# Layer 1 attention: the softmax weights turned by block transposes of VectorE and an exchange through memory instead of by TensorE

### What does this kernel compute?

```python
def _L1_attn_ref(x, wq, wk, wv, wo):
    H, KV, HD, HID = (32, 8, 128, 512)
    B, T, _ = x.shape
    q = (x @ wq).reshape(B, T, H, HD).transpose(0, 2, 1, 3)
    k = (x @ wk).reshape(B, T, KV, HD).transpose(0, 2, 1, 3)
    v = (x @ wv).reshape(B, T, KV, HD).transpose(0, 2, 1, 3)
    cos, sin = _rope_cos_sin(T)
    q = q * cos + _rotate_half(q) * sin
    k = k * cos + _rotate_half(k) * sin
    k, v = jnp.repeat(k, H // KV, axis=1), jnp.repeat(v, H // KV, axis=1)
    scores = jnp.einsum('bhtd,bhsd->bhts', q, k) * (1.0 / np.sqrt(HD))
    scores = jnp.where(jnp.tril(jnp.ones((T, T), dtype=bool)), scores, -jnp.inf)
    att = jax.nn.softmax(scores, axis=-1)
    out = jnp.einsum('bhts,bhsd->bhtd', att, v)
    return out.transpose(0, 2, 1, 3).reshape(B, T, H * HD) @ wo

x = _layernorm(x + _L0_attn_ref(x, ...)); x = _layernorm(x + _L0_ffn_ref(x, ...))
x = _layernorm(x + _L1_attn_ref(x, ...)); x = _layernorm(x + _L1_ffn_ref(x, ...))
```

### Which lines change?

For all steps but the last, the weights are no longer turned by TensorE. VectorE transposes each 32x32 block of `p` into `blocks` (`blocks_turned`), one DMA writes `blocks` to a DRAM tensor, and four DMAs read it back into `pT`, so that each block lands on the partitions it belongs to. The high and low halves are then made from SBUF (`blocks_high`, `blocks_low`), and the products of the values read `pT` in runs of 32 columns. The values are computed one step later (n-2), the rows one step later too (n-3), and V has two buffers. The loads of the next group's weights are issued between the exchanges. `blocks` shares its place with the first FFN weights, which are loaded after the last exchange. The last step still uses TensorE's transposes.

```diff
+        V = (tuple(turned_q[:, i * S:(i + 1) * S].rearrange("p (t d) -> p t d", t=TT) for i in range(2)),
+             tuple(q[0][:, 2 * i:2 * i + 2, 0:P] for i in range(2)))
...
+        BL, NB = 32, 3 * HG
+        p_sent = blocks.rearrange("p (s c q) -> p c s q", s=P // BL, c=NB)
+        p_lines = p_blocks.rearrange("(a s) (b r) -> b s a r", s=BL, b=P // BL)
+        pT_by_block = tuple(t[:].rearrange("p (a c q) -> p c a q", a=P // BL, c=NB) for t in pT)
...
         def _(sp):
+            def blocks_out(m):
+                sp.wait_ge(p_turned, 3 * m + 3)
+                if m > 0:
+                    sp.wait_ge(pT_in, 64 * m)
+                sp.dma_start(p_blocks, blocks).then_inc(p_out, 16)
+            def blocks_in(m):
+                sp.wait_ge(p_out, 16 * m + 16)
+                if m > 0:
+                    sp.wait_ge(o_done, 2 * m)
+                for i in range(P // BL):
+                    dst = pT[1][i * BL:(i + 1) * BL, :].bitcast(F32).rearrange("p (a r) -> p a r", a=P // BL)
+                    sp.dma_start(dst, p_lines[i]).then_inc(pT_in, 16)
...
+            for m in range(STEPS - 1):
+                blocks_out(m)
+                blocks_in(m)
+                if m % B == 2 and m // B + 1 < G:
+                    load_qkv(m // B + 1)
+                if m % B == B - 1:
+                    load_wo(m // B + 1)
...
-            def step(n, b, g, g_rows):
+            def step(n, b, g, g_rows, odd):
                 if not isinstance(n, int) or n >= 2:
                     scores(n - 1)
                 project(n, b, g)
-                turn(n - 1)
+                if not isinstance(n, int) or n >= 3:
+                    rows(n - 3, g_rows)
                 if not isinstance(n, int) or n >= 2:
-                    rows(n - 2, g_rows)
-                values(n - 1)
+                    values(n - 2, odd)
...
             scores(STEPS - 1)
+            rows(STEPS - 3, G - 1)
+            values(STEPS - 2, 0)
+            turn(STEPS - 1)
             rows(STEPS - 2, G - 1)
-            turn(STEPS - 1)
-            values(STEPS - 1, last=True)
+            values(STEPS - 1, 1, by_block=False)
...
+            def blocks_high(m):
+                act.wait_ge(pT_in, 64 * m + 64)
+                if not (isinstance(m, int) and m == 0):
+                    act.wait_ge(o_done, 2 * m)
                 for i in range(3):
+                    c = slice(4 * i, 4 * i + 4)
+                    act.activation(pT_by_block[0][:, c], pT_by_block[1][:, c].bitcast(F32), ACT.Copy).then_inc(pT_hi, 1)
...
                 keys(n)
+                if not isinstance(n, int) or n >= 2:
+                    blocks_high(n - 2)
+                queries(n, 0)
                 queries(n, 1)
...
+            def blocks_turned(m):
+                dve.wait_ge(p_ready, 8 * m + 8)
+                if not (isinstance(m, int) and m == 0):
+                    dve.wait_ge(p_out, 16 * m)
+                for c, keys_of in ((slice(0, 8, 2), slice(2 * P, 3 * P)), (slice(1, 8, 2), slice(0, P)), (slice(8, 12), slice(P, 2 * P))):
+                    dve.transpose(p_sent[:, c], p[:, :, keys_of].rearrange("p h (s q) -> p h s q", q=BL)).then_inc(p_turned, 1)
+            def blocks_low(m):
                 for i in range(3):
                     dve.wait_ge(pT_hi, 3 * m + 1 + i)
+                    c = slice(4 * i, 4 * i + 4)
+                    t = pT_by_block[1][:, c]
+                    dve.tensor_tensor(t, t.bitcast(F32), pT_by_block[0][:, c].bitcast(F32), ALU.subtract).then_inc(pT_lo, 1)
...
+            def step(n, odd, b_rows, split=None, complete=None):
+                scored(n - 1, 1 - odd, None if isinstance(n, int) and n < 3 else n - 3)
                 keys(n)
                 normalised(n - 1)
                 queries(n, 0)
                 queries(n, 1)
+                if not isinstance(n, int) or n >= 2:
+                    blocks_low(n - 2)
+                blocks_turned(n - 1)
                 if complete is not None:
                     statistics(complete)
-                turned(n - 1)
-                if not isinstance(n, int) or n >= 2:
-                    accumulate(n - 2, b_rows)
+                if not isinstance(n, int) or n >= 3:
+                    accumulate(n - 3, b_rows)
...
+        Y, ffn_first = sb("Y", [P, NT, D]), sb("ffn_first", [P, n1 + D])
+        raw1, b2, blocks = ffn_first[:, 0:n1], ffn_first[:, n1:n1 + D], ffn_first[:, 0:3 * D]
+        p_blocks = nc.dram_tensor("p_blocks", [P, 3 * D], F32, kind="Internal").ap()
```

More of the change, by code:

```diff
@@ L1377, in _, with attention1 @@
             epilogue(B - 1)
-def attention1(nc, x2, x2T_hi, x2T_lo, w_attn, w_ffn, b2_row, cos, sin, mask, ident, stage, early, rows_t, raw1, b2, Y, x2T_stored, Wk, Wv, Wq, bank, turned_q, turned_k, vT, weights, handed, mhalf, begun):
+def attention1(nc, x2, x2T_hi, x2T_lo, w_attn, w_ffn, b2_row, cos, sin, mask, ident, stage, early, rows_t, raw1, b2, Y, x2T_stored, Wk, Wv, Wq, bank, turned_q, turned_k, vT, weights, handed, mhalf, begun, blocks, p_blocks):
     G, HG, HD = 8, 4, 128
@@ L1401, in attention1 @@
         q32, q, tmp, k32, k = rotated_views(turned_q, rows_t, weights)
-        V = tuple(turned_q[:, i * S:(i + 1) * S].rearrange("p (t d) -> p t d", t=TT) for i in range(2))
+        V = (tuple(turned_q[:, i * S:(i + 1) * S].rearrange("p (t d) -> p t d", t=TT) for i in range(2)),
+             tuple(q[0][:, 2 * i:2 * i + 2, 0:P] for i in range(2)))
         p = rows_t[:, HG * S:HG * S + 3 * HG * P].rearrange("p (h t) -> p h t", h=HG)
         pT = pair("pT", [P, 3 * HG * P])
+        BL, NB = 32, 3 * HG
+        p_sent = blocks.rearrange("p (s c q) -> p c s q", s=P // BL, c=NB)
+        p_lines = p_blocks.rearrange("(a s) (b r) -> b s a r", s=BL, b=P // BL)
+        pT_by_block = tuple(t[:].rearrange("p (a c q) -> p c a q", a=P // BL, c=NB) for t in pT)
         o = turned_q[:, 2 * S:6 * S].rearrange("p (h t) -> p h t", h=HG), sb("o_lo", [P, HG, S], F32R)
@@ L1409, in attention1 @@
         Q0, KVB, S0, SQ0, Y0 = 0, 2, 3, 5, 6
-        ffn_in, xt_in = sem("ffn_in"), {b: sem(f"xt_in{b}") for b in (2, 3)}
-        y_in, raw_in = sem("y_in"), sem("raw_in")
+        xt_in = {b: sem(f"xt_in{b}") for b in (2, 3)}
+        raw_in, p_out, pT_in = sem("raw_in"), sem("p_out"), sem("pT_in")
+        XT_LOADS = 32 * (B - 3)
         w_hi, wkv_lo, wq0_lo, wq1_lo, wo_lo = sem("w_hi"), sem("wkv_lo"), sem("wq0_lo"), sem("wq1_lo"), sem("wo_lo")
@@ L1458, in _, with load_qkv, load_wo @@
         def _(sp):
+            def blocks_out(m):
[10 more added lines that the diff above has]
+                    sp.dma_start(dst, p_lines[i]).then_inc(pT_in, 16)
+            def load_qkv(g):
+                sp.wait_ge(wo_lo, g)
+                sp.dma_start(raw, wa[:, g, 0:KV + QO]).then_inc(raw_in, 16)
+            def load_wo(g):
+                sp.wait_ge(wkv_lo, g)
+                sp.wait_ge(wq0_lo, g)
+                sp.wait_ge(wq1_lo, g)
+                sp.dma_start(raw[:, 0:QO], wa[:, g, KV + QO:]).then_inc(raw_in, 16)
             for b in range(2, B):
@@ L1464, in _ @@
                     sp.dma_start(raw[:, 0:QO], wa[:, 0, KV + QO:]).then_inc(raw_in, 16)
[L1465 to L1476, removed]
+                    sp.dma_start(Y[:], x2).then_inc(xt_in[2], 16)
+            for m in range(STEPS - 1):
[5 more added lines that the diff above has]
+                    load_wo(m // B + 1)
+            sp.dma_start(raw1[:], w_ffn[:, 0, 0:raw1.shape[1]]).then_inc(xt_in[3], 16)
+            sp.dma_start(b2[:], b2_row.partition_broadcast(P)).then_inc(xt_in[3], 16)
+            sp.wait_ge(xt_in[3], XT_LOADS + 32)
         @block.tensor
@@ L1501, in project @@
                 for h in range(HG):
-                    if h % 2 == 0 and (not isinstance(n, int) or n >= 2):
-                        pe.wait_ge(o_lo, 2 * n - 3 + h // 2)
+                    if h % 2 == 0 and (not isinstance(n, int) or n >= 3):
+                        pe.wait_ge(o_lo, 2 * n - 5 + h // 2)
                     for kt in range(KT):
@@ L1518, in scores @@
                 pe.wait_ge(q_lo, 2 * m + 2)
-                pe.wait_ge(pT_lo, 3 * m)
+                pe.wait_ge(masked, 8 * m)
                 for h in range(HG):
@@ L1552, in rows, with values @@
                     mm.then_inc(y_done, 1)
-            def values(m, last=False):
+            def values(m, slot, by_block=True):
+                v = V[slot]
                 pe.wait_ge(v_lo, m + 1)
@@ L1557, in values @@
                     pe.wait_ge(pT_lo, 3 * m + 1 + i)
[L1558 to L1561, removed]
+                    if not isinstance(m, int) or m < STEPS - 2:
+                        pe.wait_ge(q_parts, 2 * m + 5 + i)
+                    if by_block:
+                        x = tuple(t[:, 4 * i:4 * i + 4] for t in pT_by_block)
+                        out = bank[:, Q0 + i, :].rearrange("p (c a q) -> p c a q", c=4, q=BL)
+                    else:
```

(184 more changed lines are left out.)

### What does the profiler show before the change?

The page is one execution under the profiler, slowest core; times in us unless marked ns, Lnnn a source line. Parts: engine busy times, 40 slices in busy tenths (PEclk is TensorE's granted clock), DMA queues, the critical chain, the costliest instruction groups (busy, mean ns, idle before and its releaser), DMA issues. The chain is left out here.

```text
span 2186.0 us, 45039 instructions
## 1 busy us (share of the span) xinstructions
PE 2129.5 (97%) x14656; PEld 1868.8 (85%) x14656; DVE 1502.5 (69%) x4832; ACT 1067.4 (49%) x2791; POOL 739.6 (34%) x656
## 2 busy tenths in 40 slices
PE   7899999998999999999999999999999999999998
PEld 5677777766899999999999999999999997888886
DVE  5466666665777778777777777778787895333336
ACT  6888887883444434444445345444444443222222
POOL 5454454422323333324324324234233235110011
PEclk9999999999999999999999999999999999999999
DMA  2121101123500000000000001001000000100002
GB/s 92 40 69 49 48 10 38 39 78 114 229 0 20 30 0 19 29 0 19 29 0 19 29 0 47 1 0 48 0 0 19 0 0 30 30 22 26 19 19 77
DMA packets 19833, 73.06 MB, mean 33 GB/s; under 512 B 2624, under 2 KB 3136, under 8 KB 17600
## 3 DMA queue, kind: packets, MB, share of 16 engines
q1 hardware_dynamic: 19776, 72.36, 9.3%
HBM read 55.57 MB, written 16.78 MB: 33 GB/s over the span
## 5 line engine op out<-in xcount | busy, mean ns | idle before, releaser
L1640 ACT ACTIVATE kept_rows<-kept_rows,a_nmax 128x128 f32<-128x128 f32 (+1 forms) x512 | 227.4, 446 | 63.1 <-DVE a_nmax L1734 61.9
L986 DVE CUSTOM_DVE_ANT_0 kept_weights<-bank,kept_mask 128x256 f32<-128x256 f32 (+1 forms) x512 | 152.1, 353 | 126.7 <-issue 79.5
L1654 ACT ACTIVATE kept_turned_q<-kept_rows 128x256 fp32r<-128x256 f32 x126 | 52.8, 419 | 362.7 <-POOL kept_rows L1453 362.7
L1453 POOL TENSOR_TENSOR kept_rows<-kept_rows,kept_weights 128x512 f32<-128x512 f32 x126 | 163.6, 1298 | 190.4 <-DVE kept_weights L49 190.4
L1848 POOL TENSOR_TENSOR kept_weights<-kept_weights 128x256 f32<-128x256 f32 x63 | 46.6, 740 | 511.3 <-DVE kept_weights L49 511.3
L26 PE MATMUL bank<-a_XT_hi,kept_Wq_lo 128*128 (+1 forms) x768 | 214.4, 279 | 0.0
L25 PE MATMUL bank<-a_XT_lo,kept_Wq_hi 128*128 (+1 forms) x768 | 214.4, 279 | 0.0
L24 PE MATMUL bank<-a_XT_hi,kept_Wq_hi 128*128 (+1 forms) x768 | 214.4, 279 | 0.0
L24 PE MATMUL bank<-a_Wo_hi,kept_turned_q 128*128 128x512 f32 x512 | 206.8, 404 | 0.0
L25 PE MATMUL bank<-a_Wo_lo,kept_turned_q 128*128 128x512 f32 x512 | 201.2, 393 | 0.0
L26 PE MATMUL bank<-a_Wo_hi,a_o_lo 128*128 128x512 f32 x512 | 200.5, 392 | 0.0
(11 more groups left out here) (352 smaller groups left out, 6612.9 us busy)
## 6 DMA issues: line engine op xcount, KB each, us to landing
kept_stage<-w_attn SPq DMA_DIRECT2D x7, 1536.0 KB, 6.1
kept_stage<-w_attn SPq DMA_DIRECT2D x8, 1024.0 KB, 4.8
kept_raw<-w_ffn SPq DMA_DIRECT2D x8, 513.0 KB, 3.5
kept_rows<-xT SPq DMA_DIRECT2D x8, 512.0 KB, 5.7
l_X<-x SPq DMA_DIRECT2D x8, 512.0 KB, 3.9
x<-l_X SPq DMA_DIRECT2D x16, 256.0 KB, 2.0
x2T_hi<-kept_stage SPq DMA_DIRECT2D x8, 512.0 KB, 4.3
x2T_lo<-kept_stage SPq DMA_DIRECT2D x8, 512.0 KB, 5.2
```

Of the source, the lines that this page charges most:

```text
L986: dve.tensor_tensor_reduce(t, src, msk, -SCALE, BIG, ALU.add, ALU.min, nmax[:, st, j:j + 1]).then_inc(masked, 1)
L1453: eng.tensor_tensor(q32[:, hs, :], q32[:, hs, :], tmp[:, hs, :], ALU.add).then_inc(q_rot, 1)
L1640: act.activation(t, t, ACT.Exp, bias=nmax[:, j:j + 1], scale=-1.0, accum_out=rsum[:, j:j + 1]).then_inc(exp_done, 1)
```

### What were the times without the change?

| | |
|---|---|
| time, median of 3 runs | 2186.04 us (2185.71 to 2186.43) |
| profiled execution | 2187.78 us, its span 2186.0 us |
| busy share of the span | TensorE 97%, VectorE 69%, ScalarE 49%, GpSimd 34% |
| granted TensorE clock, mean | 0.991 of full speed |
| attention of layer 1 | from about 541 to 1806 us of the span |

### Did it help?

Change in run time: +2.8%.

The changed kernel takes 2247.82 us (median of 4 runs, 2246.02 to 2250.22) against 2186.23 us: a ratio of 1.028, 95% interval 1.0262 to 1.0298. It is 62 us slower, where 2155 us was forecast.

A forecast was written before the change was run, and what follows sets the result against it. TensorE was taken to bound the attention; its 83 us gain (2104 us) was cut by VectorE's round: 31 us saved in plain steps, less border, last-step and drain losses, with somewhat cheaper block transposes, gave 2155 us, range 2112 to 2205.

The forecast's parts named there:

- TensorE alone would need 18.57 us: Attention step without the twelve weight transposes, about 1.3 us; 63 steps would give back 83 us: 2104 us.
- its round of 19.3 us a step: VectorE's in-order work in a plain attention step with three block transposes added: 0.6 us under the old period.
- 13.7, 1.9, 1.9, 1.3 and 0.65: VectorE's round in us: values' to weights' low halves, then low halves, block transposes, additions to Y, first output half.
- somewhat less: VectorE's block transposes cost somewhat under 0.63 us each, since they read one operand; with this the forecast was 2155 us.
- the other terms: Some 52 plain steps save 31 us; seven weight-halving steps lose 5; last four lose about 2 each; drain some 3.
- The way to the other side that was named: A 4-byte block transpose costs 1.1 us instead of 0.63: VectorE's round 20.7 us, time 2225 us; slower had chance 0.23.
- The exchange takes some 11 us with 15 free: Between block transposes and the next step's low halves, 786 KB goes out and in through memory within the free time.
- Steps that also halve a weight: Seven attention steps go 0.7 us over the old period and lose 5 us.
- the last four: Last four attention steps, VectorE already busy 36.85 of 40 us: about 2 us lost each.
- the drain: At the attention's end, a longer drain loses some 3 us.

### Why was the prediction wrong?

**The main cause: the low halves of the weights moved from PSUM to SBUF, and there they collide with GpSimd.** Three of them cost 1.89 us a step while one operand was in PSUM, and 3.35 us in the changed kernel, while GpSimd rotated the queries. A version that leaves out most of GpSimd's share (16 columns of each head are left) and keeps all else of the change brought them to 1.96 us, the step from 20.11 to 18.72 us, and the kernel from 2247.82 to 2159.04 us. The difference of 89 us is about 63 steps of 1.39 us (3.35 less 1.96), which is 88 us. In the kernel before, only swapping that PSUM operand for one in SBUF lengthened the three from 1.89 to 3.17 us.

The Trainium skill says it as well: the page SBUF — State Buffer, under "Who interferes with whom", states that a VectorE instruction with two SBUF inputs contends with a GpSimd instruction that reads SBUF, and that the ports the two engines share are an exclusive lock. The traces agree: 1.90 us for three with no GpSimd operation ahead of them against 3.35. When the low halves were narrowed to a quarter of their columns, one could still take 1389 ns, where 277 suffice.

Point by point:

- *TensorE bounds the attention, and the transposes hold 1.3 us of each step, so that TensorE alone would need 18.57 us.* Right before the change. Afterwards TensorE no longer bounds it: in a plain step it waits 0.58 us for the low halves of the weights and 0.30 us for those of the values. The 18.57 us are about right too: with GpSimd's share cut, TensorE has no gap in a plain step of 18.72 us.
- *VectorE works in order, and its round of 19.3 us a step takes part of the gain.* The mechanism was right, and this sum is where the forecast failed. It priced the low halves at the 1.9 us of a subtraction that read PSUM, and looked at their columns, not at where the operands lie and what GpSimd does then; they measured 3.35 us. The step measured 20.11 us, 0.24 us over the old 19.87 us instead of 0.6 us under it. Without the collision the round is 18.72 us: the rest of the sum was too high by 0.6 us, and by 0.7 as its terms stand, since 13.7, 1.9, 1.9, 1.3 and 0.65 make 19.45 and not 19.3. Durations were added where operations start closer together, and small waits went away. The two errors partly cancelled, by luck.
- *Block transposes cost 0.63 us each or somewhat less, since they read one operand.* Right at 0.63: three take 1.88 us. For "somewhat less", and for its reason, there was no row, and no run shows either. Yet it carried 16 us of the forecast: the other terms (31 us saved in the plain steps; 5, 8 and 3 lost) give 2171 us, not 2155. The way to the other side that was named, 1.1 us a transpose, had about the right price (3.35 us for three) for the wrong instruction.
- *The exchange takes some 11 us with 15 free and stays hidden.* Right in the steady state: between 1000 and 1600 us ScalarE waited for it once, for 0.3 us. Not at the start, where the first exchange is issued behind the loads of x: its write landed 16.6 us after its issue (median 3.2), VectorE idled 5.35 us, and the first 8 steps lost 8.4 us.
- *Steps that also halve a weight (split the next group's weights into high and low halves) lose 0.7 us each, the last four about 2, the drain 3.* All too small, and against the kernel before this is where most of the time went. VectorE has no slack left, so the 1.43 us of its split and 0.71 us of idle time behind it lengthen one step to 22.26 us. TensorE then starts the next step late, after a wait of 2.46 us, and its granted clock averages 0.66 of full speed from 1180 to 1185 us: for a part of them it stands at the lower of its two levels (1.2 of 2.4 GHz), and products start every 0.21 us instead of every 0.12. That step takes 21.10 us. How much of it the late start costs and how much the clock was not separated. The last steps took 22.5 to 23.7 us each instead of 19.9, and the stretch from the last step's masks to the end grew by 11 us.

Over 48 middle steps the kernel lost 25.6 us, although TensorE had 1.3 us a step less to do. That gain existed but lay off the path: with most of GpSimd's share left out, the kernel came out 28 us faster than the kernel before. Its plain step of 18.72 us is within 0.15 us of TensorE's own 18.57; whether a kernel that does all of the work can come as close is open. The version whose low halves cover only a quarter of the columns was meant to show TensorE's limit, and stayed at 18.91 us, since its low halves still waited for GpSimd.

Moving the low halves ahead of the queries, where GpSimd is idle, brought them to 1.89 us, but the kernel only to 2232.22 us: the queries then reach GpSimd later, and the scores wait for it, in a step of 19.65 us.

### What carries over to other kernels?

When a change moves an operand from PSUM to SBUF, price the instruction anew: look at which operands lie in SBUF, and at what GpSimd does in that stretch of the timeline, not only at the width. When work leaves the busiest engine for one with 20% idle time (as VectorE had here), follow the second engine's round from one operation to its next occurrence, waits included; if the slack is smaller than the work that comes, it becomes the bound, and everything that it absorbed before (group boundaries, statistics, the drain) comes to light. The same form elsewhere in one trace (here three in 1.90 us and three in 3.35 us) can point to a cause before any run.

### What did the runs show of the hardware?

- The collision costs both sides, and the wait does not shrink with the width of the instruction that waits: GpSimd's 128x512 addition went from 1.30 to 1.74 us, its 128x32 addition from 0.25 to 0.76 us, and a 128x128 low half of VectorE ranged from 277 to 1389 ns.
- VectorE transposes 128x512 float32 in 32x32 blocks, SBUF to SBUF, in 0.66 us, about what a subtraction of that size takes alone (0.68 us).
- A 768 KB write to memory landed 3.2 us after its issue, and each of four 192 KB reads back 3.8 us after its own (medians); the first write, issued behind the loads of x, landed after 16.6 us.
- Behind the subtraction that splits the queries' weights, in the last of a group's steps, VectorE idles 0.71 us (up to 1.70 us in the run with the narrowed low halves) that the trace puts down to no other engine; why was not tried.
